# Two-layer graph network on a dense adjacency: both-layer chunks as two passes of paired 64-column tiles instead of one of 128 columns

### What does this kernel compute?

```python
# x (8192, 64), adj (8192, 8192), two weights (64, 64), all f32
x = layernorm(x + (adj @ x) @ L0_gnn_weight)
a = adj + eye(8192)
deg = a.sum(axis=1)
dinv = where(deg > 0, deg ** -0.5, 0)
x = layernorm(x + (dinv[:, None] * a * dinv[None, :]) @ x @ L1_gnn_W)   # layernorm over 64 features, eps 1e-5
```

### What was edited?

A both-chunk is no longer one stationary of 128 columns. `add_both` goes; such a chunk is now the same four narrow matmuls as any other use, once with `y` and once with `z` (twice four instructions of 64 columns, where there were four of 128). The second copy of `y`, the ScalarE copy that made it and its semaphore go; the SBUF that this frees holds two more slots (19 in place of 17). The bank of a sum is now chosen by the layer and the half of the array by the half of the block's rows (it was the other way round): the two matmuls of a pair write the two halves of one bank, and ScalarE copies a finished sum with one instruction of 128 partitions in place of two of 64. The order of the uses is unchanged.

```diff
@@ -46,7 +46,7 @@
 EPS = 1e-5
 TINY = 1.1754944e-38
 CHUNK_TILES = 2
-SLOTS = 17
+SLOTS = 19
 X_SLOTS = 2
 PAIRS = 3
 TURN_LAG = 2
@@ -237,9 +237,8 @@
         ident = sb("ident", [P, D])
         from_agg = sb("from_agg", [P, 2 * D])
 
-        yzy = sb("yzy", [P, TILES, 3, D])
-        y, y_again = yzy[:, :, 0, :], yzy[:, :, 2, :]
-        z = yzy[:, :, 1, :]
+        y = sb("y", [P, TILES, D])
+        z = sb("z", [P, TILES, D])
 
         g = sb("g", [P, TILES, D])
         dinv = sb("dinv", [P, TILES])
@@ -286,7 +285,6 @@
         eps_set = sem("eps_set")
         x_products = sem("x_products")
         x_copied = [sem(f"x_copied_by_{e}") for e in ("scalar", "vector")]
-        y_doubled = sem("y_doubled")
         agg_copied = sem("agg_copied")
         halves_turned = sem("halves_turned")
         rows_read = sem("rows_read")
@@ -302,9 +300,9 @@
         out_stored = sem("out_stored")
         dve_step = sem("dve_step")
 
-        def half_of(layer, a):
-
-            return slice(0, D) if (layer == 1) == (a == 0) else slice(D, P)
+        def half(a):
+
+            return slice(D * a, D * a + D)
 
         block = ctx.enter_context(nc.Block())
 
@@ -357,24 +355,12 @@
                 pe.wait_ge(reader, GROUPS // 2)
             pe.wait_ge(y_ones, 1)
 
-            def add_both(pair, s, c, first):
-
-                for k in range(CHUNK_TILES):
-                    for a in range(2):
-                        mm = pe.matmul(banks_ps[:, 2 * pair + a, :],
-                                       yzy[:, c * CHUNK_TILES + k, a:a + 2, :].rearrange(
-                                           "p s d -> p (s d)"),
-                                       slots[:, s, k, COLS * a:COLS * a + COLS],
-                                       start=first and k == 0, stop=False)
-                return mm
-
-            def add_one(layer, pair, s, c, first, last):
+            def add(layer, pair, s, c, first, last):
 
                 stationary = y if layer == 1 else z
                 for k in range(CHUNK_TILES):
                     for a in range(2):
-                        column_tile = half_of(layer, a)
-                        mm = pe.matmul(banks_ps[column_tile, 2 * pair + a, :],
+                        mm = pe.matmul(banks_ps[half(a), 2 * pair + layer - 1, :],
                                        stationary[:, c * CHUNK_TILES + k, :],
                                        slots[:, s, k, COLS * a:COLS * a + COLS],
                                        start=first and k == 0, stop=last and k == CHUNK_TILES - 1)
@@ -382,18 +368,17 @@
 
             def turn(layer, n):
 
+                pe.wait_ge(agg_copied, n + 1)
+                if n:
+                    pe.wait_ge(rows_read, n)
                 for a in range(2):
-                    pe.wait_ge(agg_copied, 2 * n + a + 1)
-                    if n and a == 0:
-                        pe.wait_ge(rows_read, n)
-                    half = half_of(layer, a)
                     for q in range(HT):
-                        part = agg_sb[half, q * P:(q + 1) * P]
+                        part = agg_sb[half(a), q * P:(q + 1) * P]
                         if layer == 1:
-                            mm = pe.matmul(tiles_ps[:, a * HT + q, :], part, from_agg[half, :],
+                            mm = pe.matmul(tiles_ps[:, a * HT + q, :], part, from_agg[half(a), :],
                                            start=True, stop=True)
                         else:
-                            mm = pe.matmul(rows_ps[a][:, q, :], part, ident[half, :],
+                            mm = pe.matmul(rows_ps[a][:, q, :], part, ident[half(a), :],
                                            start=True, stop=True)
                     mm.then_inc(halves_turned, 1)
 
@@ -407,16 +392,12 @@
                         n_loaded += 1
                     for layers, pair, first, last, copied in parts[n_use]:
                         if 2 in layers and c * CHUNK_TILES // BT == z_known:
-                            if z_known == 0:
-                                pe.wait_ge(y_doubled, 1)
                             z_known += 1
                             pe.wait_ge(z_ready, z_known)
                         if copied:
-                            pe.wait_ge(agg_copied, 2 * copied)
-                        if len(layers) == 2:
-                            mm = add_both(pair, s, c, first)
-                        else:
-                            mm = add_one(layers[0], pair, s, c, first, last)
+                            pe.wait_ge(agg_copied, copied)
+                        for layer in layers:
+                            mm = add(layer, pair, s, c, first, last)
                     mm.then_inc(chunk_used, 1)
                     n_use += 1
                 elif step[0] == "turn":
@@ -442,19 +423,14 @@
 
             for writer in x_copied:
                 act.wait_ge(writer, GROUPS // 2)
-            act.wait_ge(y_ones, 1)
-            nc.scalar.copy(y_again, y).then_inc(y_doubled, 1)
-
             act.wait_ge(eps_set, 1)
             n_one = n_final = 0
             for n, (layer, b, final) in enumerate(turns):
                 act.wait_ge(chunk_used, uses_by_end[n])
                 if n:
                     act.wait_ge(halves_turned, 2 * n)
-                for a in range(2):
-                    half = half_of(layer, a)
-                    nc.scalar.copy(agg_sb[half, :], banks_ps[half, 2 * pairs[n] + a, :]
-                                   ).then_inc(agg_copied, 1)
+                nc.scalar.copy(agg_sb[:], banks_ps[:, 2 * pairs[n] + layer - 1, :]
+                               ).then_inc(agg_copied, 1)
                 if layer == 1:
                     n_one += 1
                     act.wait_ge(rows_mixed, n_one)
```

### Where does the old version spend its time?

How to read it: one execution, slowest core, us unless ns; L and a number is a source line. 1 busy time by engine, 2 the same in 40 slices (tenths; PEclk the granted TensorE clock), 3 DMA queues, 4 the chain that set the end, 5 groups by cost and what they waited for, 6 DMA issues and landing times.

```text
span 1005.8 us, 8506 instructions
## 1 busy us (share of the span) xinstructions
PE 985.9 (98%) x3768; PEld 409.8 (41%) x3768; DVE 115.6 (11%) x318; ACT 60.0 (6%) x122; POOL 0.2 (0%) x4
## 2 busy tenths in 40 slices
PE   7999999999999999999999999999999999999996
PEld 7833323333333343434343343433334444333333
DVE  1200200200020020002000012000002000032233
ACT  1210100000000000000000010000000000011111
POOL 0000000000000000000000000000000000000000
PEclk9999999999999999999999999999999999999898
DMA  8889999999989969994999968999977999989991
GB/s 350 368 359 421 421 422 421 389 414 422 378 315 424 421 241 371 381 423 159 363 389 370 422 250 322 403 357 394 368 261 304 422 347 335 335 310 423 422 421 57
DMA packets 51156, 361.46 MB, mean 359 GB/s; under 512 B 5808, under 2 KB 6064, under 8 KB 7600
## 3 DMA queue, kind: packets, MB, share of 16 engines
q1 hardware_dynamic: 49968, 358.83, 89.8%
q10 hardware_dynamic: 1152, 2.10, 0.5%
HBM read 358.81 MB, written 2.10 MB: 359 GB/s over the span
## 4 chain that ended last, share of the span: by engine, by line
PE 92%; DMA 6%; DVE 1%; ACT 0%; issue 0%; SPq 0%; ACTq 0%; DVEq 0%
PE banks_ps L377 46%; PE banks_ps L364 38%; DMA slots<-adj_chunks 5%; PE banks_ps L353 4%; PE banks_ps L396 3%; PE banks_ps L393 1%; DMA slots<-xT_halves 1%; DVE mixed L571 0%; DVE g L587 0%; DVE mixed L563 0%; DVE sums L582 0%; ACT squares L470 0%; ACT agg_sb L456 0%; ACT root L473 0%; ACTq L476 0%
## 5 line engine op out<-in xcount | busy, mean ns | idle before, releaser
L377 PE MATMUL banks_ps<-slots,yzy 128*64 128x512 f32 x2320 | 514.3, 598 | 3.6 <-DMA slots<-adj_chunks 2.3
L364 PE MATMUL banks_ps<-slots,yzy 128*128 128x512 f32 x888 | 393.9, 598 | 0.5 <-DMA slots<-adj_chunks 0.5
L377 PEld LDWEIGHTS banks_ps<-slots,yzy 128*64 128x64 f32 x2320 | 164.0, 138 | 338.4 <-issue 329.7
L364 PEld LDWEIGHTS banks_ps<-slots,yzy 128*128 128x128 f32 x888 | 164.8, 190 | 220.3 <-issue 217.8
L456 ACT COPY agg_sb<-banks_ps 64x512 f32<-64x512 f32 x52 | 30.1, 579 | 789.6 <-PE banks_ps L377 774.3
L563 DVE TENSOR_TENSOR mixed<-banks_ps,dinv 128x256 f32<-128x256 f32 x36 | 15.2, 424 | 517.2 <-PE banks_ps L396 516.8
L532 DVE TENSOR_TENSOR g<-banks_ps,g 128x512 f32<-128x512 f32 x8 | 5.5, 692 | 319.2 <-PE banks_ps L393 319.2
L353 PE MATMUL banks_ps<-mixed,slots 64*128 64x192 f32 x128 | 40.3, 527 | 1.3 <-DMA slots<-xT_halves 1.3
L353 PEld LDWEIGHTS banks_ps<-mixed,slots 64*128 64x128 f32 x128 | 39.6, 333 | 1.7 <-DVE from_agg L511 1.5
L396 PEld LDWEIGHTS banks_ps<-ident,agg_sb 64*128 64x128 f32 x288 | 28.2, 197 | 17.8 <-issue 9.5
L396 PE MATMUL banks_ps<-ident,agg_sb 64*128 64x64 f32 x288 | 30.8, 289 | 3.2 <-ACT agg_sb L456 3.2
(11 more groups left out here) (48 smaller groups left out, 81.2 us busy)
## 6 DMA issues: line engine op xcount, KB each, us to landing
slots<-adj_chunks SPq DMA_DIRECT2D x340, 1024.0 KB, 10.1
slots<-xT_halves SPq DMA_DIRECT2D x4, 512.0 KB, 6.6
out<-g ACTq DMA_DIRECT2D x8, 256.0 KB, 7.3
squares<-consts SPq DMA_DIRECT2D x1, 96.0 KB, 2.0
mixed<-weights SPq DMA_DIRECT2D x1, 64.0 KB, 1.9
ident<-identity SPq DMA_DIRECT2D x1, 32.0 KB, 2.9
```

What stands on the lines that cost most here:

```text
L364: mm = pe.matmul(banks_ps[:, 2 * pair + a, :], yzy[:, c * CHUNK_TILES + k, a:a + 2, :].rearrange("p s d -> p (s d)"), slots[:, s, k, COLS ...
L377: mm = pe.matmul(banks_ps[column_tile, 2 * pair + a, :], stationary[:, c * CHUNK_TILES + k, :], slots[:, s, k, COLS * a:COLS * a + COLS], ...
```

### How fast was the old version?

| | before |
|---|---|
| median of 3 runs | 1005.35 us (1003.64 to 1006.11) |
| span of the profiled execution | 1005.8 us |
| TensorE busy | 985.9 us, 98% |
| VectorE, ScalarE busy | 115.6 us, 60.0 us |
| HBM traffic | 361.46 MB, mean 359 GB/s, up to 424 GB/s in a slice |
| chunk loads of 1 MB | 340 |
| granted TensorE clock | full, but for tenths of 8 and 9 in the last slices |

### What was predicted before the run?

TensorE, busy 98% of the span, was taken to set the time. Changes of form 6 us, slots about 2 us and copies 0 to 0.5 us made about 8 us off 1005.35: 997.5 us, between 993 and 1004.

### Did it help?

New time over old: 0.9826, so faster.

The kernel after takes 987.94 us (median of 4 runs, 987.43 to 988.27), the one before 1005.64 us in the same comparison: a ratio of 0.9826 (95% interval 0.981 to 0.9841), 17.7 us less. The profiled execution spans 985.6 us (1005.8 before).

The account below looks back on a forecast made before the run.

Parts of the forecast that it names:

- Equal streaming price: Matmul stream on TensorE: 888 wide records become 888 narrow pairs at the same 0.429 us each, so 0 us change.
- The change of form: Starts of wide runs among narrow ones on TensorE: about 40 runs at 0.15 us each, 6 us saved in all.
- The slots: Chunk transfers: two more slots hold two more chunks ahead, cutting 2.8 us of TensorE waits, another 2 us or so saved.
- The copies and banks: Doubled copy of y and split sum copies run beside the matmuls; their removal was to give 0 to 0.5 us.
- the feared loss: Narrow pairs writing halves of one bank overlap less: 1% on all 2048 pairs costs 9 us, 2% gives about 1015 us.

### Why the change gained 17.7 us, and the prediction only 8

The prediction was 997.5 us with a range of 993 to 1004, about 8 us less than before; the time is 987.94 us, against 1005.64 for the kernel before. It named the right causes and had both too small: 6 us for the changes between 128-column (wide) and 64-column (narrow) matmuls, where 12.2 were measured, and 2 us for the two more slots, where 3.8 were. "Record" below is one entry of the trace; each matmul instruction shows as two.

**The main cause is the price of changing between 128-column and 64-column matmuls.** The kernel before had 74 changes between wide and narrow runs, at about 0.17 us each, and the kernel after has none. With the both-layer chunks made narrow, and nothing else changed, it took 991.64 us against 1003.79: 12.2 us less, by the count 0.165 us per change. With half of the wide matmuls kept but 210 changes it took 1027.0 us; with the same half and 432 changes, 1066.6 us. Per added change that is 0.171 and 0.175 us; the four kernels, with 0, 74, 210 and 432 changes, lie close to a straight line (the one with 432 was timed once). The number of wide matmuls, which is the same in the last two kernels, doesn't explain their 40 us. Seen in the trace, the first weight load behind a change is not done under the matmul before it: it starts with the new form's first matmul at 447.83 us, after the load engine had been idle for 0.76 us, where within a run its gaps are 0.24 to 0.29 us. The price falls in two pieces, as the starts of the records show. Two wide records ahead of a change hold until the next start for 0.95 us (446.88 to 447.83) where they stream in 0.86, so 0.09 us is lost before the first narrow weights begin to load; the second narrow load then follows after 0.48 us (448.31) and the third after 0.43 (448.74), another 0.05 us. Into the wide form it is 0.10 and 0.10 us: in the median of the kernel's changes the last narrow pair holds until the first wide start for 0.529 us and the first wide record until the second for 0.533. So half of the price or more lies ahead of the first load of the new form. The Trainium skill, "TensorEngine Tiling (Array Packing)", section "Key Properties", says that changing the tiling mode, unlike changing the tile, drains TensorE. The traces agree with a pause at the change of form, 0.15 to 0.20 us, and none at a change of weights within the form (from y to z). That the first piece is the array draining and the second the load that wasn't done ahead is a reading of the trace; no run here holds the two apart.

**Equal streaming price: right.** The prediction held that a 128-column record and a pair of 64-column ones cost the same, 0.429 us. After the change 72 narrow records take 15.45 us from start to start, 0.429 us a pair, as before it; twice the instructions for such a chunk take no longer.

**The change of form: mechanism right, size wrong.** The prediction read 0.19 and 0.16 us beyond the records of a wide and a narrow run from the timeline, and then wrote "0.15 us for each" of about 40 wide runs, 6 us. This is the step that failed, in both factors. There were 48 wide runs (between 650 and 720 us runs of only 8 wide records alternate with narrow ones of 8, and the prediction's lengths of 16 to 32 came from 560 to 640 us alone). And a wide run between two narrow ones takes away two starts, its own and that of the narrow run behind it: 0.19 + 0.16 = 0.35 us and not 0.15. In the trace 28 of the 48 stood so, 18 beside one narrow run and 2 between turns (the small matmuls that transpose a finished sum). The two prices that it had read, multiplied by the changes, 38 x 0.16 + 36 x 0.19, give 12.9 us, and 12.2 was measured, 0.25 us for each wide run.

**The slots: direction right, half the size.** "Another 2 us or so" for two more slots came from 2.8 us of waits for chunks. Taken back to 17 slots, the changed kernel took 991.69 us against 987.94 with 19, 3.8 us more, and its trace shows 4.3 us in the stretch from 109 to 187 us. The waits shown there were 2.9 us in six pieces; each also costs about 0.2 us to start the stream again, which no row of waits lists: with it they are 4.1 us. That restart is the term that the prediction left out; it had also allowed for only part of the waits to go, and all six did.

**The copies and banks: right to leave out.** Two kernels with narrow matmuls and 17 slots, one with the old bank layout, the doubled y and the split copies and one without, took 991.64 and 991.69 us. Between the second turn and the one ahead of the last final blocks their traces and that of the kernel after span 717.75, 717.74 and 717.75 us, where the kernel before takes 730.60. So the feared loss, pairs that overlap less when they write halves of one bank, isn't there either.

**The rest.** 12.2 + 3.8 makes 16.0 of 17.7 us. The 1.7 us that is left is no third cause that shows: the 12.2 us was measured against a time of 1003.79 us for the kernel before and the 17.7 against 1005.64, the same kernel in two comparisons, and these differ by 1.85 us. Within the traces the two causes are the whole: from the first turn to the one ahead of the last final blocks the kernel before takes 809.09 us, with narrow matmuls alone 796.25, and the kernel after 791.64, so 12.8 + 4.6 = 17.4 us. Outside that stretch one source of scatter shows: near the end TensorE waits for a copied sum for 1.6 to 1.7 us, and behind that its granted clock may fall for a while. The 64 records behind this wait took 16.47 us in the profiled execution before (granted clock 0.50, 1.2 GHz, from 934 to 938 us), 15.65 us after, 15.20 us in the kernel after with 17 slots, and 13.95 us with narrow matmuls alone, at full clock. The wait ahead of them was 1.56, 1.67, 1.67 and 1.57 us, so its length doesn't tell when the clock falls, and no experiment here holds this apart from chance.

### What carries over to other kernels?

Where TensorE never rests, count the changes of matmul form (columns of the array in use) in the order of work and give each its price from the timeline: the start-to-start time of a run less its records at the rate of a long one. Count over the whole span, not in one stretch of it. A form that streams at the same rate, and that the neighbours have already, is worth taking even if it needs twice the instructions. When runs merge, both the start of the run that goes and that of the run behind it are saved; and a short wait for data costs its restart (0.2 us here) as well as its length.

### What was not expected of the hardware?

A change between 128-column and 64-column matmuls costs 0.17 us even for runs of one instruction (0.175 us for each of the 358 changes added in the kernel with 432), while a change of weights in the same form is free: eight records in 1.72 us from start to start. Pairs of 64-column matmuls that write two halves of one PSUM bank run as fast as pairs that write two banks: 64 records in 13.95 us in both kernels, and 991.69 and 991.64 us as a whole. The instruction count rose from 8506 to 10254 and the time fell all the same.
